# One DMA transpose of 4096 columns for a head's exponentials in place of two of 2048

## The edit

The two parts of a head get one tensor, in which the high part's 2048 columns are followed by the low part's. SyncE waits for both parts and issues one transpose of 4096 columns, counted on the semaphore that the high one had. ScalarE, GpSimd and TensorE all wait on that. Head 63 transposes its high part alone, as before.

```
-        ph = sb("ph", [P, 2, NCTX], F16)
-        pl = sb("pl", [P, 2, NCTX], F16)
+        parts = sb("parts", [P, 2, 2, NCTX], F16)
+        ph, pl = parts[:, :, 0], parts[:, :, 1]
...
-            def turn_hi(i):
+            def turn(i):
                 sp.wait_ge(S("ph_ready"), 2 * i + 2)
                 if i >= 3:
                     sp.wait_ge(S("o_mm"), i - 2)
-                sp.dma_start_transpose(pT[:, i % 3, 0], ph[:, i % 2, :]).then_inc(S(f"phT{i % 2}"), 16)
-
-            def turn_lo(i):
-                sp.wait_ge(S("pl_ready"), 2 * i + 2)
-                sp.dma_start_transpose(pT[:, i % 3, 1], pl[:, i % 2, :]).then_inc(S(f"plT{i % 2}"), 16)
+                if i < NHEADS - 1:
+                    sp.wait_ge(S("pl_ready"), 2 * i + 2)
+                    sp.dma_start_transpose(pT[:, i % 3].rearrange("p w t q -> p (w t) q"),
+                                           parts[:, i % 2].rearrange("p w n -> p (w n)")).then_inc(S(f"phT{i % 2}"), 16)
+                else:
+                    sp.dma_start_transpose(pT[:, i % 3, 0], ph[:, i % 2, :]).then_inc(S(f"phT{i % 2}"), 16)
...
             for i in range(NHEADS):
-                turn_hi(i)
-                if i < NHEADS - 1:
-                    turn_lo(i)
+                turn(i)
                 if i in LOADS:
                     load_weights(LOADS.index(i))
...
             def low_parts(i):
                 if i >= 2:
-                    gp.wait_ge(S(f"plT{i % 2}"), 16 * (i // 2))
+                    gp.wait_ge(S(f"phT{i % 2}"), 16 * (i // 2))
...
             def average_lo(h):
                 b, s = h // H, h % 3
-                if h < NHEADS - 1:
-                    pe.wait_ge(S(f"plT{h % 2}"), 16 * (h // 2 + 1))
-                else:
+                if h == NHEADS - 1:
                     pe.wait_ge(S("last_turned"), 2)
```

More of the change, by code:

```diff
@@ L105, in build @@
         vrow = pw[0:NVEC, 1, 512:640]
-        plf = pl[:, :, :].rearrange("p s n -> p (s n)").bitcast(F32)
-        phf = ph[:, :, :].rearrange("p s n -> p (s n)").bitcast(F32)
+        phf, plf = (parts[:, s].rearrange("p w n -> p (w n)").bitcast(F32) for s in range(2))
         cxf = cx[:, :, :].rearrange("p t d -> p (t d)")
```

## What the kernel has to compute

```
q = xn @ Wq                      # 4 batches, 128 queries, 16 heads of 64
k, v = split(cn @ Wkv)           # 2048 context keys, and one null key
sim = einsum('bhid,bhjd->bhij', q * scale, k)
attn = softmax(where(mask, sim, max_neg))
out = einsum('bhij,bhjd->bhid', attn, v) @ Wo
x = x + _ln(out)
```

## The kernel as it stood

| | |
|---|---|
| median of 3 runs | 445.0 us (444.6 to 445.28) |
| the profiled execution | 447.78 us, span 446.1 us |
| TensorE matmul, busy | 428.9 us (96%) |
| VectorE, busy | 393.4 us (88%) |
| ScalarE, busy | 339.8 us (76%) |
| GpSimd, busy | 327.9 us (74%) |
| SyncE's DMA queue, packets' time as a share of 16 engines' span | 94.1% |
| chain that ended last | PE 56%, DVE 32%, issue 4%, DMA 3%, ACT 3% |

### One profiled run, no edit

How to read it: one execution, slowest core, us unless ns; L and a number is a source line. 1 busy time by engine, 2 the same in 40 slices (tenths; PEclk the granted TensorE clock), 3 DMA queues, 4 the chain that set the end, 5 groups by cost and what they waited for, 6 DMA issues and landing times.

```text
span 446.1 us, 10363 instructions
## 1 busy us (share of the span) xinstructions
PE 428.9 (96%) x3951; PEld 310.2 (70%) x3951; DVE 393.4 (88%) x945; ACT 339.8 (76%) x440; POOL 327.9 (74%) x209
## 2 busy tenths in 40 slices
PE   4999999999999999999999999999999999998996
PEld 3875567567777776777777776767767667777765
DVE  5668899989999999999899799998799989998775
ACT  1487765898688798987888998879887796787463
POOL 1147659767777897877889988769998999888410
PEclk9999999999999999999999999999999999999999
DMA  8906999999999999999999999999999999997000
GB/s 268 384 16 124 176 198 176 177 167 166 180 170 200 199 154 183 211 206 205 203 189 215 179 197 206 214 207 196 200 209 197 204 179 202 204 189 116 4 2 25
DMA packets 274705, 79.12 MB, mean 177 GB/s; under 512 B 265359, under 2 KB 272352, under 8 KB 274272
## 3 DMA queue, kind: packets, MB, share of 16 engines
q1 hardware_dynamic: 272656, 76.36, 94.1%
q10 hardware_dynamic: 2000, 2.10, 1.5%
HBM read 11.60 MB, written 0.26 MB: 27 GB/s over the span
## 4 chain that ended last, share of the span: by engine, by line
PE 56%; DVE 32%; issue 4%; DMA 3%; ACT 3%; POOL 1%; SPq 0%; DVEq 0%; POOLq 0%; ACTq 0%
PE ps L1366 54%; DVE mx L952 13%; DVE cs L930 2%; DMA cs<-in_Wq 2%; DVE cx L945 2%; DVE osb L972 1%; DMA ring<-pl 1%; DVE osb L970 1%; DVE den L979 1%; DVE absorb L996 1%; DVE ql L1058 1%; ACT pw L568 1%; POOL pl L394 1%; DVE rden L981 1%; DVE cs L937 1%
## 5 line engine op out<-in xcount | busy, mean ns | idle before, releaser
L394 POOL TENSOR_TENSOR pl<-pw,ph 128x1024 f16<-128x1024 f32 x128 | 271.1, 2140 | 69.7 <-ACT ph L577 56.7
L568 ACT ACTIVATE pw<-ps,negm 128x1024 f32<-128x1024 f32 x128 | 135.6, 1111 | 66.6 <-DVE negm L956 66.6
L1366 PE MATMUL ps<-ring,cs 128*128 128x128 f16 (+1 forms) x2112 | 179.8, 243 | 2.3 <-DMA ring<-pl 1.4
L1366 PEld LDWEIGHTS ps<-ring,cs 128*128 128x128 f16 x2112 | 157.7, 98 | 14.9 <-DMA ring<-pl 1.5
L952 DVE TENSOR_REDUCE mx<-ps 128x1 f32<-128x1024 f32 x128 | 153.1, 1220 | 10.0 <-PE ps L1366 8.0
L1366 PE MATMUL ps<-cs,qh 128*128 128x512 f16 x512 | 141.8, 379 | 0.5 <-ACT pw L568 0.4
L577 ACT ACTIVATE ph<-pw 128x1024 f16<-128x1024 f32 x128 | 128.1, 1055 | 0.6 <-DMA ring<-ph 0.6
L1366 PEld LDWEIGHTS ps<-cs,qh 128*128 128x128 f16 x512 | 49.3, 98 | 51.1 <-issue 4.6
L1366 PE MATMUL ps<-cs,ql 128*128 128x512 f16 x256 | 76.1, 379 | 0.0
L1366 PEld LDWEIGHTS ps<-cs,ql 128*128 128x128 f16 x256 | 25.0, 98 | 30.2
L1366 PEld LDWEIGHTS ps<-wvo,osb 128*128 128x128 f32 x128 | 23.2, 190 | 11.7 <-DVE osb L972 4.5
(11 more groups left out here) (235 smaller groups left out, 397.7 us busy)
## 6 DMA issues: line engine op xcount, KB each, us to landing
cx<-in_ctx SPq DMA_DIRECT2D x3, 1024.0 KB, 12.4
cx<-in_w SPq DMA_DIRECT2D x8, 256.0 KB, 3.4
cs<-in_w SPq DMA_DIRECT2D x8, 256.0 KB, 3.6
cx<-in_ctx SPq DMA_DIRECT2D x2, 512.0 KB, 8.2
cs<-in_Wkv ACTq DMA_DIRECT2D x2, 512.0 KB, 9.9
ring<-ph SPq DMA_TRANSPOSE x64, 4.9
ring<-pl SPq DMA_TRANSPOSE x63, 4.6
cs<-in_Wo ACTq DMA_DIRECT2D x1, 512.0 KB, 13.5
```

The source lines that it names most:

```text
L394: G.tensor_tensor(pl[:, i % 2, keys], pw[:, unit % 4, :], ph[:, i % 2, keys], ALU.subtract).then_inc(S("pl_ready"), 1)
L568: A.activation(pw[:, unit % 4, :], region(unit), ACT.Exp, bias=negm[:, i:i + 1]).then_inc(S("p32_ready"), 1)
L1366: return T.matmul(o, a, b_, start=start, stop=stop, **k)
```

## Expected

TensorE mostly sets 5.65 us a head; after the change the buffer loop binds at 12.1 us per two heads, not 11.3. 0.4 us a head, 25 us over some 61 heads, about a fifth absorbed: 445 + 20 = 465 us, range 442 to 484.

## Measured

Change in run time: +11.4%.

The kernel takes 497.8 us after the change (median of 4 runs, 496.8 to 500.19) and 445.14 us before it in the same comparison. The medians differ by 52.7 us. The ratio, formed over all runs in the chip's faster state and not from the two medians, is 1.1143, with a 95% interval from 1.1084 to 1.1203: slower.

A forecast was written before the change was run, and what follows sets the result against it.

The forecast's parts named there:

- a loop through the two buffers, closed by ScalarE's wait, binds after the change: Two-deep exponential buffers: ScalarE must wait for the whole joined transpose; two heads need 12.1 us where they have 11.3.
- the issue taken off the queue: SyncE queue: the change saves one DMA issue per head but moves no fewer bytes; no gain entered the sum.
- the size of the joined loop: Buffer loop after the change: 5.42 us plus 6.7 us, 12.1 us for two heads where they have 11.3.
- 5.42 us to the end of the low part: One head shown: ScalarE's copies of the high part begin at 201.84 and GpSimd ends at 207.26, 5.42 us.
- 6.7 us to the landing: Joined transpose of 4096 columns: about 4.5 us to issue, then 2.2 us until it lands, 6.7 us.
- 4.5: SyncE queue: one transpose of 4096 columns takes about 4.5 us to issue, from two issues of 2.02 and 2.49 us.
- the forecast 2.2 us: Joined transpose: landing trails the end of issue as the low one's does, 4.7 - 2.49 = 2.2 us.
- excess had been put at 0.8 us: Joined loop: two heads need 12.1 us where they have 11.3; that is 0.4 us a head.
- heads which are longer anyway would absorb a fifth: Heads lengthened by weight loads or casts absorb about a fifth of the 25 us lost over some 61 heads.
- The strongest way to the other side: Long transpose lands in about 5.5 us, loop takes 10.9, GpSimd's 11.5 us of waits go: 442 us; faster's chance 0.2.

## Review

### Why the prediction was right in its direction and wrong in its size

The prediction was 465 us with a range of 442 to 484; the kernel takes 497.8 us.

**The main cause.** Head i+2 may write its exponentials only when those of head i have been transposed. Before the change, half of the transposing (the high part) was done while GpSimd still made the low part, and each engine waited only for its own half. The change puts all of it in one line: copy, subtract, issue and land both halves, and only then copy again. Averaged over heads 14 to 59 of the trace that is 5.69 us from the start of the copies to the end of the low part, 0.15 us until the issue, 7.23 us until the landing and 0.11 us until the next copies: 13.18 us for two heads, where the kernel before takes 11.39 us. TensorE, VectorE and GpSimd then wait for that loop. With the subtraction cut short and the long transpose kept, the same kernel took 443.1 us, and the loop had slack again (0.66 us from landing to copies). The kernel before took 442.08 us with the same cut and its two transposes.

**Right: a loop through the two buffers, closed by ScalarE's wait, binds after the change.** ScalarE's copies waited 87.4 us for the transpose after the change and 0.6 us before. In the Trainium skill, "Perfetto Trace Analysis", section "Optimization Strategy", a gap that repeats on an engine which should be saturated is said to be a possible sign of too few buffers. The trace agrees: TensorE fell from 96% to 89% with the same instructions, and ScalarE's copies began within 0.3 us of the landing in 43 of 46 heads. A third buffer was not tried.

**Right: the issue taken off the queue was put at nothing in the sum.** Two short transposes, issued back to back where the long one is and waited for together, took 495.36 us. In the Trainium skill, "DMA: Bandwidth & Descriptors", section "Rules for kernel authors", many small transfers are to be made one large one, and those under 64 KB are said to be mostly overhead. Each of the two here moves 2048 x 128 x 2 bytes = 512 KB, and in a loose loop two of them took 442.08 us and one long one 443.1 us; no overhead to save shows.

**Failed: the size of the joined loop, forecast at 12.1 us for two heads.** It was the sum of 5.42 us to the end of the low part and 6.7 us to the landing, the first and the issue in the second read from one head. Averaged over 46 heads the first was 5.69 us, as the two subtractions of a head took 4.38 us together and not 4.22, and began 1.31 us after the copies and not 1.20. The second was 7.23 us: the issue of 4096 columns took 5.02 us on average and not 4.5, and the landing trailed its end by 2.21 us. The head that was read had two quick issues, 2.02 and 2.49 us; over the same 46 heads of the kernel before they average 2.72 and 2.48 us, 5.20 us together, so its own trace already spoke against 4.5. That the trail came out at the forecast 2.2 us is luck: it was a median landing less the issue of one head, and the low transposes of the kernel before trail by 2.54 us on average. Two short steps were left out, 0.15 us until the issue starts and 0.11 us from landing to copies. Together that is 0.27 + 0.5 + 0.26, one microsecond, in a loop whose excess had been put at 0.8 us. The excess is a small difference of two long times, 13.18 - 11.39 = 1.79 us, so a 9% error in the loop more than doubled it.

**Nearly right: that heads which are longer anyway would absorb a fifth.** Heads 2 to 9, 6.6 us each before the change, took 52.6 us together before it and 52.8 us after it, so eight of some sixty heads, about an eighth, hid their whole part of the excess. Heads 14 to 59 took 262.5 and 305.1 us; the weight loads and casts that fall among them are in that mean, and there they did not hide it.

**Where the time went.** At 1.79 us for two heads, 60 heads would lose 54 us. In the two profiled executions, whose spans differ by 48.9 us, the 60 heads from 2 to 61 took 349.9 and 396.5 us: 46.6 us more, as eight of them lost nothing. From the copies of head 62 to the end it was 49.9 and 56.2 us, 6.3 us more, for which the prediction had no term: there TensorE stood idle for 4.80 us until the last joined transpose had landed (1.36 us for the last low one before the change), and its granted clock was one half from 451.0 to 457.8 us. Ahead of the copies of head 2 it was 46.3 and 42.3 us, 4.0 us less; that stretch varied between 42.3 and 46.3 us over the eight profiled executions, and the 46.3 us are those of the kernel before.

**How the parts of the change add up.** The same kernel was taken apart into its two effects. With the joint wait alone it took 449.87 us (ratio 1.0077), with the high transpose late alone 470.52 us (1.0534), and with both, as two short transposes, 495.36 us (1.1099). The long transpose instead of them gives 497.8 us (1.1143), and the buffers side by side, with transposes and waits as before, 447.12 us (1.0017). The two effects are worth more together than one by one, 11.0% against 0.8 + 5.3%, because a wait costs only what it lengthens a loop by beyond the 11.39 us that two heads take anyway. The joint wait costs 0.8% while the high transpose leaves early and the low one follows the subtraction by 0.60 us: two heads take 11.64 us. Lateness costs 5.3% while ScalarE waits for the high transpose alone and GpSimd for the low one, which stands behind it on the queue: 12.28 us. With both, ScalarE waits for all of it, 13.13 us.

**The strongest way to the other side did not come.** It was that one long transpose, with a start and a completion fewer, lands in about 5.5 us and the kernel gets faster. The median was 6.8 and the mean 7.23 us: issue and landing of twice the columns took what two short ones take back to back (7.38 us from the end of the low part against 7.41).

### What to carry to other kernels

Before merging two DMAs, write down the loop that each closes: who may write the source again, and what that one waited for before. Two transfers of which the first leaves during the making of the second's data are an overlap, and merging them gives up the overlap for the price of one issue. Where a loop is near the period already, take the average of its legs over many turns, not one turn's, and count the short waits between them, because the cost is the difference of two long times.

### What the runs showed that was not expected

- The chain of waits put 60% of the span on DMA, yet the transposes were not the limit: with the low part made earlier the same DMAs, landing a little later (7.61 against 7.23 us), were carried once in 5.62 us. A chain that runs through landings tells of a loop that they close, and not of a carrier that is full.
- TensorE's granted clock fell to one half in three stretches of the kernel after, and before the change it was full in all of the span. The granted clock in 40 equal slices, first before and then after (9 is 90% or more):

```profile
PEclk9999999999999999999999999999999999999999
```

```profile
PEclk9999999999899999999899999999999999997999
```

  The windows of the kernel after (us, busy of PE, PEld, DVE, ACT and POOL, granted clock, DMA share, GB/s) show the stretch ahead of one fall, the fall, and the stretch behind:

```profile
225.00:235.90 10.90, 8.83 (x73) 5.84 (x70) 8.80 (x21) 6.38 (x9) 6.73 (x4) 1.00 1.06 190
235.90:239.30 3.40, 3.40 (x27) 2.91 (x25) 1.43 (x7) 3.40 (x5) 2.43 (x2) 0.50 1.16 217
239.30:245.00 5.70, 5.70 (x51) 4.14 (x50) 4.36 (x12) 3.94 (x5) 5.70 (x4) 1.00 0.72 152
```

TensorE had been idle for 2.07 us, waiting for a transpose, just ahead of the fall, and the average of that head took 4.45 us in place of 2.81, as its timeline shows:

```profile
228.04 2.81 PE L1364 MATMUL ps<-ring,cs 128*128 128x128 f16 x33
...
235.73 4.45 PE L1364 MATMUL ps<-ring,cs 128*128 128x128 f16 x33 [2.07 <-DMA ring<-parts]
```

  The granted half is 1.2 GHz and the full clock 2.4 GHz. The three stretches (from 126.7, 235.9 and 451.0 us, the third after the last head's copies) last 13.65 us together, so at most half of that, 6.8 of the 52.7 us, is the clock's. That it follows from the waits is argued, not isolated by a run, but the trace speaks for it: the first stretch came 1.3 us after an idle time of 2.34 us, the second 0.2 us after one of 2.07 us, and the third fell into one of 4.80 us. In the eight profiled executions the clock fell within the 64 heads only in the three kernels whose loop took over 12 us for two heads.
- With GpSimd's subtraction cut short, some of VectorE's work became faster. The sum of two operands at line 930 took 1577 ns before, and 676 ns in the kernel before with the short subtraction (line 931 there); the maximum out of PSUM kept its time (1220 and 1223 ns). The groups of VectorE, first before and then with the short subtraction:

```profile
L952 DVE TENSOR_REDUCE mx<-ps 128x1 f32<-128x1024 f32 x128 | 153.1, 1220 | 10.0 <-PE ps L1366 8.0
...
L930 DVE TENSOR_TENSOR cs<-cx,cs 128x508 f16<-128x508 f32 x12 | 18.9, 1577 | 0.0
```

```profile
L953 DVE TENSOR_REDUCE mx<-ps 128x1 f32<-128x1024 f32 x128 | 155.8, 1223 | 30.4 <-PE ps L1367 26.6
...
L931 DVE TENSOR_TENSOR cs<-cx,cs 128x508 f16<-128x508 f32 x12 | 8.1, 676 | 0.0
```

  So the runs with the short subtraction have a lighter VectorE besides the shorter loop. The comparison of one long with two short transposes is free of that, since both have it; how much of the return from 497.8 to 443.1 us it gave was not measured, but the same edit took only 4 us from the kernel before (442.08 beside 446.21 us).
